# One TRN2 core, gated attention followed by eight experts: the opening's v products by pairs, b0's place, the ow split, borders, expert 0's passes and the last norm reordered

**Profile.** One profiled execution on the slowest core, in us unless ns is written; L12 is line 12 of the kernel. 1 busy time (PEld: TensorE's weight loads), 2 busy tenths in 40 slices (PEclk: granted clock), 3 DMA queues, 4 the chain that ended last, 5 costly groups with the idle time before them and its releaser, 6 DMA issues.

```text
span 612.7 us, 9586 instructions
## 1 busy us (share of the span) xinstructions
PE 598.7 (98%) x2912; PEld 499.9 (82%) x2912; DVE 511.3 (83%) x925; ACT 388.5 (63%) x669; POOL 298.4 (49%) x354
## 2 busy tenths in 40 slices
PE   8999999999999999999999999999999999999995
PEld 7778788878888878888878888878888888888884
DVE  6888987888977878977978868899898989887864
ACT  4783545683546582556584424769797978878653
POOL 4871624874204874204874020776464646443431
PEclk9999999999999999999999999999999999999998
DMA  8202322002322012422015205265856557475303
GB/s 272 62 1 70 104 68 70 0 30 74 104 69 69 2 35 68 110 61 68 0 35 172 54 0 172 71 199 163 219 174 155 175 151 227 134 214 157 128 0 103
DMA packets 73858, 61.90 MB, mean 101 GB/s; under 512 B 28896, under 2 KB 69600, under 8 KB 73824
## 3 DMA queue, kind: packets, MB, share of 16 engines
q1 hardware_dynamic: 73120, 60.55, 33.8%
q10 hardware_dynamic: 704, 0.93, 0.5%
HBM read 46.39 MB, written 15.09 MB: 100 GB/s over the span
## 4 chain that ended last, share of the span: by engine, by line
PE 82%; DVE 8%; POOL 3%; issue 3%; ACT 3%; DMA 1%; DVEq 0%; SPq 0%; ACTq 0%; POOLq 0%
PE A L61 14%; PE A L62 14%; PE A L63 14%; PE W L61 9%; PE W L63 8%; PE W L62 8%; PE A L2023 3%; PE A L2024 3%; PE A L2028 3%; PE W L2063 1%; PE W L2060 1%; PE W L2059 1%; PE A L2033 1%; PE A L2037 1%; PE A L2034 1%
## 5 line engine op out<-in xcount | busy, mean ns | idle before, releaser
L923 ACT ACTIVATE kn_hi<-W 128x512 fp32r<-128x512 f32 x64 | 38.1, 596 | 106.2 <-DVE W L1420 106.1
L61 PE MATMUL A<-kn_hi,v_lo 128*128 128x512 f32 x256 | 99.8, 390 | 1.1 <-DVE o L1336 1.1
L63 PE MATMUL A<-kn_hi,v_hi 128*128 128x512 f32 x256 | 99.7, 389 | 0.0
L62 PE MATMUL A<-kn_lo,v_hi 128*128 128x512 f32 x256 | 99.7, 389 | 0.0
L776 POOL TENSOR_TENSOR w_lo<-w_raw,w_hi 128x512 fp32r<-128x512 f32 x32 | 46.2, 1444 | 53.9 <-ACT w_hi L1140 53.9
L1614 DVE TENSOR_TENSOR h_lo<-h,h_hi 128x512 fp32r<-128x512 f32 x64 | 53.5, 837 | 14.8 <-ACT h L1114 14.3
L1113 ACT ACTIVATE h_hi<-A,b1c 128x512 fp32r<-128x512 f32 x64 | 44.0, 687 | 28.8 <-PE A L63 24.9
L61 PEld LDWEIGHTS A<-kn_hi,v_lo 128*128 128x128 f32 x256 | 48.1, 188 | 11.8 <-issue 1.7
L63 PEld LDWEIGHTS A<-kn_hi,v_hi 128*128 128x128 f32 x256 | 48.1, 188 | 10.1
L62 PEld LDWEIGHTS A<-kn_lo,v_hi 128*128 128x128 f32 x256 | 48.0, 188 | 10.1
L1415 DVE SCALAR_TENSOR_TENSOR kt<-W,bias 128x512 f32<-128x512 f32 x64 | 43.8, 685 | 14.6 <-PE W L63 14.3
(11 more groups left out here) (254 smaller groups left out, 1750.4 us busy)
## 6 DMA issues: line engine op xcount, KB each, us to landing
w_raw<-in_w SPq DMA_DIRECT2D x16, 1024.0 KB, 6.6
xres<-in_x SPq DMA_DIRECT2D x8, 512.0 KB, 3.5
x_dram<-xres SPq DMA_DIRECT2D x8, 512.0 KB, 3.0
xf<-x_dram SPq DMA_DIRECT2D x16, 256.0 KB, 5.4
xr<-x_dram SPq DMA_DIRECT2D x16, 256.0 KB, 7.7
out<-xr SPq DMA_DIRECT2D x14, 256.0 KB, 3.4
xin<-in_x SPq DMA_DIRECT2D x3, 1024.0 KB, 5.3
hats_dram<-xhat SPq DMA_DIRECT2D x6, 512.0 KB, 3.0
```

The source lines that it names most:

```text
L61: nc.tensor.matmul(out, w_lo, x_hi, start=start, stop=False)
L62: nc.tensor.matmul(out, w_hi, x_lo, start=False, stop=False)
L63: return nc.tensor.matmul(out, w_hi, x_hi, start=False, stop=stop)
```

**Old kernel.**

| what | value |
|---|---|
| median of three runs | 614.36 us |
| the profiled execution's own time | 614.61 us |
| its span in the profile | 612.7 us |
| PE busy | 598.7 us (98%), 2912 matmuls |
| VectorE (DVE) busy | 511.3 us (83%) |
| ScalarE (ACT) busy | 388.5 us (63%) |
| GpSimd (POOL) busy | 298.4 us (49%) |
| granted TensorE clock, mean | 0.997 of full speed |

**Computes.**

```
# attention, on n = layernorm(x)
xn = layernorm(n) * ln_w + ln_b
u, v, base = split(silu(xn @ uv_w.T + uv_b))       # 512, 512, 128 wide
q, k = rope(base * gamma[0] + beta[0]), rope(base * gamma[1] + beta[1])
kernel = square(relu(q k^T / sqrt(128) + bias[j - i]))   # within each chunk of 1024 rows
x = x + layernorm((u * (kernel @ v)) @ o_w.T + o_b + n)
# experts, on n = layernorm(x); each of 8 experts takes 512 of the 4096 rows
a = (layernorm(n) * g + b) @ attn_w + attn_b + n
y = gelu(a @ w1[e] + b1[e]) @ w2[e] + b2[e]
x = x + layernorm(gelu(y @ next_w + next_b) + n)
```

**Modification.**

- Opening: the v products of tiles 0 and 1 (then 2 and 3, and 4 and 5) are issued as a pair: high x high for both, high x low weights, then low rows x high weights. ScalarE writes the two high halves of a chunk before their unrounded copies. The second chunk is transposed inside the first pair, the third chunk behind u1. b0's conversions on ScalarE go ahead of v's; the sine product of q goes from GpSimd to VectorE; u's low weights are made in three pieces; statistics, splits and hats stand in another order; 14 and 4 warm-up matmuls stand where 16, 4 and 2 stood.
- ow: ScalarE's high part is made at step 1 rather than 6 of batch 0, VectorE's low part at step 3 rather than 8.
- Borders and shortcut: the second score product of a batch goes behind the last v product; k's second high part, the first two kn high parts, the shortcut steps, the hats and the statistics of the next batch move by one step.
- Expert 0: the normalising of the last batch's second half goes from VectorE to ScalarE; the low part of l5's second half goes from step 3 to 4, and the split of the next layer's weights from 4 to 5.
- End: the last two down products are done for y's first half and then its second, ahead of the bias products; the last norm subtracts the mean on ScalarE (it doesn't need the rate) and multiplies and adds in one VectorE instruction; the tiles are stored in order 0, 1, 2, 3, and the last store is issued by ScalarE.

Declarations of semaphores and the rename of `first_stats` are left out.

```diff
         chunk_copy = ((tq[:, 0:2 * P], tq[:, 2 * P:4 * P]), (tqs[:, 0:2 * P], tqs[:, 2 * P:4 * P]),
-                      (tk[:, :], tks[:, :]))
-
-        last_order = (0, 1, 3, 2)
+                      (u[:, KE - 1, HALF:], u[:, KE - 2, HALF:]))
+
+        last_order = (0, 1, 2, 3)
...
             load_residual(NX - 1)
-            for i, t in enumerate(last_order):
+            for i, t in enumerate(last_order[0:TH - 1]):
                 sp.wait_ge(last_dve, i + 1)
...
                 rope_k_affine(0, 0)
-                q_sin(0, 0)
                 rope_k(0, 0)
                 k_low(0, 0)
+                first_shortcut_rates()
                 rope_k_affine(0, 1)
...
+            def first_u_low(a, b):
+                es = slice(a * P, b * P)
+                nc.gpsimd.tensor_tensor(uvw_lo[:, :, es], uvw_raw[:, :, es], uvw_hi[:, :, es].bitcast(f32),
+                                        ALU.subtract).then_inc(uvw_u_split, 1)
+
             first_rate(0)
-            first_rate(1)
             pool.wait_ge(uvw_v_hi, 1)
...
                                     ALU.subtract).then_inc(uvw_v_split, 1)
+            first_rate(1)
             bias_row()
+            pool.wait_ge(uvw_u_hi, 1)
+            first_u_low(0, 1)
+            first_u_low(1, 2)
             first_rate(2)
-            pool.wait_ge(uvw_u_hi, 1)
             pool.wait_ge(first_hat, 3)
-            for half in range(2):
-                es = slice(half * E // 2, (half + 1) * E // 2)
-                nc.gpsimd.tensor_tensor(uvw_lo[:, :, es], uvw_raw[:, :, es], uvw_hi[:, :, es].bitcast(f32),
-                                        ALU.subtract).then_inc(uvw_u_split, 1)
-            first_shortcut_rates()
+            first_u_low(2, 4)
             pool.wait_ge(rope_loaded, 32)
             pool.wait_ge(col_loaded, 16)
-            pool.wait_ge(first_ready, 6)
             first_stage1()
...
                 pool.wait_ge(gstats_ready, NX + 2 * r + 1)
-                nc.gpsimd.tensor_tensor(g1[:, ts, :], gmv[:, ts, 1:2], eps[:, ts, :], ALU.add).then_inc(gfin_steps, 1)
-                pool.wait_ge(gfin_steps, NX + r)
+                nc.gpsimd.tensor_tensor(gnm[:, ts, :], zero[:, ts, :], gmv[:, ts, 0:1], ALU.subtract
+                                        ).then_inc(last_shift, 1)
+                pool.wait_ge(last_var, r + 1)
                 nc.gpsimd.tensor_tensor(g2[:, ts, :], g1[:, ts, :], mhalf[:, ts, :], ALU.pow).then_inc(last_rate, 1)
...
                     gain, shift = col[:, C_LNW + k:C_LNW + k + 1], col[:, C_LNB + k:C_LNB + k + 1]
-                    src = chunk_bank[c][k][:, 0:(b - a) * P]
-                    nc.scalar.activation(xn_hi[:, k, a * P:b * P], src, ACT.Identity, bias=shift, scale=gain)
-                    nc.scalar.activation(chunk_copy[c][k], src, ACT.Identity, bias=shift, scale=gain
-                                         ).then_inc(first_staged, 1)
+                    nc.scalar.activation(xn_hi[:, k, a * P:b * P], chunk_bank[c][k][:, 0:(b - a) * P], ACT.Identity,
+                                         bias=shift, scale=gain).then_inc(first_high, 1)
+                for k in range(KH):
+                    gain, shift = col[:, C_LNW + k:C_LNW + k + 1], col[:, C_LNB + k:C_LNB + k + 1]
+                    nc.scalar.activation(chunk_copy[c][k], chunk_bank[c][k][:, 0:(b - a) * P], ACT.Identity,
+                                         bias=shift, scale=gain).then_inc(first_staged, 1)
...
+                first_base_half(0)
                 first_v_tile(0)
-                first_v_tile(1)
                 first_xn(2)
-                first_base_half(0)
                 act.wait_ge(uvw_v_split, 2)
                 act.wait_ge(uvw_b_split, 1)
-                act.wait_ge(uvw_u_split, 2)
+                act.wait_ge(uvw_u_split, 3)
                 first_u_tile(0)
                 first_u_tile(1)
+                first_v_tile(1)
+                high(0, 0, q_staged, tq, q_hi, q_hi_ready)
+                first_u_tile(2)
                 first_v_tile(2)
-                first_u_tile(2)
+                first_u_tile(3)
                 first_v_tile(3)
-                first_u_tile(3)
-                high(0, 0, q_staged, tq, q_hi, q_hi_ready)
+                high(0, 0, k_staged, tk, k_hi, k_hi_ready)
                 first_v_tile(4)
-                high(0, 0, k_staged, tk, k_hi, k_hi_ready)
                 first_v_tile(5)
...
                         kn_high(c, 0)
+                        high(c, 1, k_staged, tk, k_hi, k_hi_ready)
                     if i == 7:
                         u_tile(c, i)
+                        kn_high(c, 1)
                     v_tile(c, i)
...
                         anorm(c - 1, 1)
-                        high(c, 1, k_staged, tk, k_hi, k_hi_ready)
...
                 for n in range(16):
-                    if n:
+                    if n > 1 or n and is_first(b):
                         kn_high(b, n)
                     if n == 1 and is_first(b):
-                        high(0, 1, k_staged, tk, k_hi, k_hi_ready)
-                    if n in ((2, 3) if is_first(b) else (1, 2)):
-                        for t in range(TH):
-                            shortcut(b, (n - 1 - is_first(b)) * TH + t)
-                    if n == 6 and is_first(b):
                         act.wait_ge(ow_loaded, 16)
                         nc.scalar.activation(ow_hi[:, :, :], ow_raw, ACT.Copy).then_inc(ow_hi_ready, 1)
+                        high(0, 1, k_staged, tk, k_hi, k_hi_ready)
+                    if n in (2, 3):
+                        for t in range(TH):
+                            shortcut(b, (n - 2) * TH + t)
                     if n == 5 and is_first(b):
...
                         continue
-                    if n == (8 if is_first(b) else 7):
+                    if n == 8:
                         hat(b + 1, 0)
...
                         turned(e + 1, 1)
+                    if f == 4 and first:
+                        anorm(B - 1, 1)
                     if f == (6 if first else 5) and ahead:
...
-            def last_norm(t):
+            def last_centre(t):
                 act.wait_ge(last_shift, t // 2 + 1)
-                nc.scalar.activation(g[:, t, :], g[:, t, :], ACT.Identity, bias=gnm[:, t, :], scale=g2[:, t, :]
-                                     ).then_inc(last_normed, 1)
+                nc.scalar.activation(g[:, t, :], g[:, t, :], ACT.Identity, bias=gnm[:, t, :]
+                                     ).then_inc(last_centred, 1)
...
                 last_gelu(t)
-            for t in range(TH - 1):
-                last_norm(t)
+            for t in range(TH):
+                last_centre(t)
+            act.wait_ge(last_dve, TH)
+            act.dma_start(out_v[last_order[3] // 2, NX - 1, :, last_order[3] % 2, :], xr[:, last_order[3], :]
+                          ).then_inc(out_stored, 16)
...
+            def first_q_sin():
+                dve.wait_ge(base_read_q, 1)
+                nc.vector.tensor_tensor(tqs[:, :], tqs[:, :], sinT[:, 0:HALF], ALU.mult).then_inc(q_sin_ready, 1)
+
             def rope_q_sum(c, h):
...
                 first_hats(2)
-                dve.wait_ge(uvw_b_hi, 1)
-                nc.vector.tensor_tensor(uvw_lo[:, :, 2 * E:], uvw_raw[:, :, 2 * E:],
-                                        uvw_hi[:, :, 2 * E:].bitcast(f32), ALU.subtract).then_inc(uvw_b_split, 1)
                 first_v_bias(2)
                 first_v_bias(3)
+                dve.wait_ge(rope_loaded, 32)
+                rope_q(0, 0)
+                first_q_sin()
                 first_v_low(0)
-                first_v_low(1)
+                rope_q_sum(0, 0)
                 first_xn_low(2, 0)
                 first_xn_low(2, 1)
-                dve.wait_ge(rope_loaded, 32)
-                rope_q(0, 0)
+                first_v_low(1)
+                first_v_bias(4)
                 first_v_low(2)
-                first_v_bias(4)
-                rope_q_sum(0, 0)
+                low(0, 0, q_hi_ready, tq, q_hi, q_lo, q_ready)
+                first_v_bias(5)
                 first_v_low(3)
-                first_v_bias(5)
-                low(0, 0, q_hi_ready, tq, q_hi, q_lo, q_ready)
                 first_v_bias(6)
...
                 first_v_bias(7)
-                first_v_low(5)
                 dve.wait_ge(bias_loaded, 16)
...
                 kn_low(0, 0)
+                first_v_low(5)
...
                             gate(b, 0)
+                        if n == 3 and is_first(b):
+                            dve.wait_ge(ow_hi_ready, 1)
+                            nc.vector.tensor_tensor(ow_lo[:, :, :], ow_raw, ow_hi[:, :, :].bitcast(f32), ALU.subtract
+                                                    ).then_inc(ow_split, 1)
                         if n < 15:
...
                         low(0, 1, q_hi_ready, tq, q_hi, q_lo, q_ready)
-                    if n == 8 and is_first(b):
-                        dve.wait_ge(ow_hi_ready, 1)
```

(139 more changed lines are left out.)

**Outcome.** Change in run time: -0.67%.

The changed kernel took 610.26 us, median of four executions, against 614.44 us before; the ratio is 0.9933 with a 95% interval of 0.9918 to 0.9947. The four executions were 609.25, 609.37, 611.15 and 611.21 us: the median lies between two levels nearly 2 us apart, so one number doesn't describe this kernel.

The account below looks back on a forecast made before the run. PE was taken to bound the kernel, busy for 598.7 of 612.7 us. The terms 1.9 + 1.1 + 0.6 + 0.3 + 0.8 = 4.7 us led from 614.36 to 609.7 us, range 608.2 to 612.0.

Parts of the forecast that it names:

- the opening: Start of the kernel: high parts first let PE start about 9.0 us, v0 to v3 end near 14.9; 1.9 us saved.
- the ow split: Batch 0's half, where PE waits for the gate: moved to step 3 it stands before no such wait; 1.1 us saved.
- the borders between batches: Between batches: PE doesn't wait there now, so 0; the slower case had scores waiting 1.4 us a border.
- expert 0: In expert 0: the norm goes to ScalarE, so the 0.7 us wait on h_lo mostly goes; 0.6 us saved.
- the end: Tail of the kernel: y's first half earlier saves 0.3 us, and adds right behind the second rate save 0.8 us.
- VectorE's load: In the opening: VectorE, nearly full and given the sine product, gives back some of 1.8 and 0.79, leaving 1.9 us.
- y's order: At the end: y's first half comes a block of products earlier; 0.3 us saved.
- The norm: At the end: second rate ends at 608.89, two adds of 0.38 end at 609.65 against 610.47; 0.8 us saved.
- The last store on its own queue: At the end: the last store leaves from its own queue; no separate size was given.

**Why the prediction was right in its number, and where its steps failed.**

The measured time went from 614.44 to 610.26 us, and 609.7 with a range of 608.2 to 612.0 was forecast. The cause of the gain is four small losses taken away behind the opening, three of TensorE's time and one in the tail: with the change's opening left out the kernel still took 610.06 us against 614.10, the whole gain. They are the ow split of batch 0 (1.1 us), the borders between batches (1.1 net), expert 0 (1.0) and the end (0.95). Only the ow split was run by itself, 613.18 us against 614.10; the other three sizes are read from the two traces.

- **The opening was forecast at 1.9 us: this step failed.** Its first half held: v starts at 8.03 us (9.0 forecast) and v0 to v3 are done by 14.87 us (14.9 forecast), where they were done by 16.69. The forecast then took off 0.7 us for VectorE's load (1.8 and 0.79 less 1.9), and the third chunk of rows cost more: its two low halves took 3.47 us on VectorE, 1.74 each, beside GpSimd's rotation of k, against 0.68 for one of them in the old kernel where GpSimd had only passes of 128x8, and PE stood 0.59 and 0.96 us for them, then 0.43 us for another low half in batch 0. What reached the first batch was 0.79 us. The Trainium skill, "SBUF — State Buffer", section "Who interferes with whom", says that a VectorE instruction with two inputs in SBUF contends with a GpSimd instruction that reads SBUF; the 1.74 against 0.68 us agree, though no run took GpSimd's passes away.
- **What the forecast left out is the clock, and in part of the executions it took more than the rest of the opening's gain.** With the opening put alone on the old kernel, the executions split into 614.0 us (four, level with the old kernel) and 615.4 to 616.5 us (six). In one of the latter PE was busy for 0.73 of 2 us, then its granted clock was 0.50, the 1.2 GHz level, for about 3.4 us, and products of 512 columns stepped by 0.43 us instead of 0.23: 1.7 us lost. The changed kernel has two levels too, 609.3 and 611.2; neither execution of 611.2 was traced. With its two waits filled with products that nothing reads, all five executions lay between 609.75 and 610.50 us and the one traced kept the full clock, while ten of eighteen executions of kernels with these waits lay about 2 us up. So PE's standing still is what brings the low clock; that each execution of 611.2 us had it is inferred (a late load from DRAM cost 1.2 us in others), and why only some executions are hit is open. The Trainium skill, "TensorE: Matmul & The Clock Gate", section "Wait — 56ns, not 53.3ns?", gives 426.7 ns a product of 512 columns at 1.2 GHz; the 0.43 us agree.
- **The borders between batches were forecast at 0, since the view of waits shows none there: this step failed.** PE gained 0.74, 0.77 and 0.75 us at the three borders by having other products ahead of the second score product. In the old kernel's timeline three gaps of 0.12 to 0.26 us stood at each and the view of waits named none of them. Of this, 0.69 us in batch 1 and 0.45 in batch 2 were given back at the gate in the middle of the batch and the step behind it, and nothing in batch 3, which has no next batch to prepare. The statistics of the next batch, moved by one step, are the cause: with them alone put back the lead stayed whole in both batches, and the two lower executions came down from 609.3 to 608.1 us. Net of this the borders brought 1.1 us.
- **The ow split was forecast at 1.1 us: right.** 1.13 us in the trace, 0.92 alone by the medians. The wait of 1.09 us for the gate was behind a VectorE pass that could stand five steps earlier, and nothing took its place.
- **Expert 0 was forecast at 0.6 us and brought 1.0.** The wait of 0.7 us is the part that the view names; the distance from one product to the next was longer by 1.01 us, so the view's figure was too small a measure of the gap.
- **The end was forecast at 0.3 and 0.8 us.** y's order brought 0.1: PE reaches the last layer's first product 4.24 us earlier when it was already 4.15 ahead. The norm brought 0.9: as forecast, the last adds start right behind the second rate (it ends at 604.44 and ScalarE's subtraction of the mean at 604.48, when they start). The last store on its own queue brought nothing: VectorE's last pass ends 5.11 us earlier and the span 5.1. Together 0.95 instead of 1.1. Neither half was run by itself.

So the forecast was 4.7 us against 4.2 measured: an opening priced 1.9 us that gave nothing by the median, against borders, expert 0 and the end priced at 1.7 us that gave 3.1 in the trace. The number came out because errors of both signs met, which is luck.

**What to carry to other kernels.**

Starting TensorE early is worth little if it then stands: price a reordering by the last operand of the whole stretch, and count new waits of a microsecond or two close together as a risk of another 1.7 us by the clock. Before a pass is moved ahead on a full engine, look at what stands behind it on every engine that takes its result in written order; here the third chunk's low halves, moved ahead on VectorE, traded 1.6 us of waits for one of 2.0. Measure gaps from one product's start to the next, at the same product of two traces, and not by the waits alone.

**What the runs showed of the hardware.**

- The granted clock fell to half behind waits of 0.6 and 1.0 us with one short pair of products between them (25 to 27 us), and behind a single one of 2.0 us at 34 us; ten products of 128 columns in the waits kept it whole. It stayed down for about 3.4 us in three traces though PE was busy all the time. Single waits of 1.09 us (at 69 us, old kernel) and 1.38 us (at 177 us, with the third chunk's low halves first) left it at 1.00. The two waits without a fall of the clock are in the trace of the change itself, so the same waits don't always bring it.
- A VectorE subtraction of two 128x512 operands in SBUF took 0.68 us alone and 1.7 to 1.8 us while a two-input pass of GpSimd ran. Beside GpSimd's one-input pass of the rotation it took 0.68 us, and that pass took 2.23 us (at 20.66 us of the change) instead of 1.28 in the old kernel.
- The load of the next batch's rows from DRAM, written by the kernel itself shortly before, came in time in the old kernel's trace; in kernels with the change's later parts VectorE stood 0.4 to 1.8 us for it. Waits of up to 0.8 us cost PE 0 to 0.5 us at the next score product, waits of 1.5 to 1.8 us cost it 1.2 to 1.7.
